# An 8-core decoder layer: the weights of dt are loaded from ScalarE's DMA queue instead of SyncE's

## The edit

The load of unit 0 leaves SyncE's queue. SyncE now issues x, then units 1, 2, 3 and on without it. ScalarE issues the same 512 KB into the same slot, as the sixth load of its queue, after a wait for the second half of x. The slot, the semaphore on which TensorE waits for unit 0, the bytes and the order of TensorE's work stay as they are.

```diff
@@ block.sync
             for h in range(2):
                 sp.dma_start(half(early, h), half(x_d, h)).then_inc([x_in, x_second][h], 16)
-            for u in (1, 0, *range(2, N_MIX)):
+            for u in range(1, N_MIX):
                 if u == PAR_AT:
                     for dst, src in ((par[:, CPG:], par_d[:, CPG:]), (gnw[:], gn_d)):
                         sp.dma_start(dst, src).then_inc(par_in, 16)
                 if u >= RAW:
 
                     free_raw(sp, u - RAW)
-                n = KD * P if u == 0 else UNIT
-                sp.dma_start(raw_slot(u)[:, 0:n], w_d[u, :, 0:n]).then_inc(w_in[u % RAW], 16)
+                sp.dma_start(raw_slot(u), w_d[u]).then_inc(w_in[u % RAW], 16)
@@ block.scalar
             act.dma_start(tri, const32[0:S, P:P + S]).then_inc(tri_in, 16)
+            act.wait_ge(x_second, 16)
+            act.dma_start(raw_slot(0)[:, 0:KD * P], w_d[0, :, 0:KD * P]).then_inc(w_in[0], 16)
             h_high(0)
             h_high(1)
```

## The program it belongs to

```python
# per batch row: x (112, 1024), ctx (375, 1024)
def _L0_attn_ref(x, norm_w, in_proj_w, conv_w, conv_b, dt_bias, A_log, Dp, gnorm_w, out_proj_w):
    h = x * rsqrt(mean(x * x) + EPS) * norm_w
    proj = einsum('bsd,od->bso', h, in_proj_w)
    gate = proj[..., :D_INNER]                      # 8192
    hBC = proj[..., D_INNER:D_INNER + CONV_DIM]     # 8192 + 2 * 1024
    dt = proj[..., D_INNER + CONV_DIM:]             # 128 heads
    hBC = silu(causal_conv(hBC, conv_w, conv_b))
    dt = softplus(dt + dt_bias)
    A_full = -exp(A_log)[None, None, :] * dt
    ...                                             # one chunk: M = (C B^T) * exp(segsum(A_full)); y = M (hid * dt) + D * hid
    yg = y * silu(gate)                             # then an RMS norm in 8 groups, times gnorm_w
    return x + einsum('bsd,od->bso', y, out_proj_w)

x = x + _L0_attn_ref(_layernorm(x), ...)
x = x + _L0_xattn_ref(_layernorm(x), ctx_4096)      # softmax(x ctx^T) ctx
x = x + _L0_ffn_ref(_layernorm(x), ...)             # routed scales around a sign(weight) product
```

## Where the time went without the edit

| | before |
|---|---|
| median of 3 runs | 401.8 us (400.58 to 414.87) |
| profiled execution: its time | 400.93 us |
| profiled execution: span of the slowest core | 399.1 us (cores 397.0 to 399.1) |
| PE busy | 383.2 us (96%) |
| DVE busy | 353.4 us (89%) |
| ACT busy | 334.7 us (84%) |
| DMA | 119.69 MB, mean 300 GB/s |
| chain that ended last | PE 65%; DMA 16%; ACT 7%; DVE 6% |

### One profiled run, no edit

How to read it: one execution, slowest core, us unless ns; L and a number is a source line. 1 busy time by engine, 2 the same in 40 slices (tenths; PEclk the granted TensorE clock), 3 DMA queues, 4 the chain that set the end, 5 groups by cost and what they waited for, 6 DMA issues and landing times.

```text
span 399.1 us, 6616 instructions; the slowest of 8 cores (397.0 to 399.1 us)
## 1 busy us (share of the span) xinstructions
PE 383.2 (96%) x2379; PEld 295.7 (74%) x2379; DVE 353.4 (89%) x546; ACT 334.7 (84%) x444; POOL 58.1 (15%) x73
## 2 busy tenths in 40 slices
PE   4888999999999989999999999999999999999996
PEld 4646787678777867778777877787777877777675
DVE  4388889899999989999999999999999999997475
ACT  2348999899999799998799879997899899877741
POOL 2121111110210121111111011011201400115400
PEclk9989999999999999999999999999999999999999
DMA  7999999999999999999999799998999899699401
GB/s 189 298 352 315 337 344 327 335 343 335 336 337 341 337 339 338 340 336 315 305 347 340 280 301 325 346 343 272 313 342 342 296 297 338 250 219 341 158 2 46
DMA packets 18324, 119.69 MB, mean 300 GB/s; under 512 B 2838, under 2 KB 3489, under 8 KB 4215
## 3 DMA queue, kind: packets, MB, share of 16 engines
q1 hardware_dynamic: 16994, 118.05, 89.4%
q0 software_dynamic: 864, 1.07, 1.2%
q10 hardware_dynamic: 434, 0.15, 0.2%
HBM read 118.62 MB, written 0.63 MB: 299 GB/s over the span
## 4 chain that ended last, share of the span: by engine, by line
PE 65%; DMA 16%; ACT 7%; DVE 6%; issue 4%; SPq 1%; DVEq 0%; ACTq 0%
PE proj L434 27%; PE acc L519 17%; DMA raw<-in_w 16%; PE t_pre L542 4%; PE y_ps L622 3%; PE proj L519 2%; ACT w_hi L943 1%; PE acc L896 1%; PE t_pre L415 1%; PE t_mix L597 1%; PE proj L828 1%; PE seg_ps L608 1%; DVE w_lo L1318 1%; PE y_ps L415 1%; DVE w_lo L1316 1%
## 5 line engine op out<-in xcount | busy, mean ns | idle before, releaser
L1318 DVE TENSOR_TENSOR w_lo<-raw,w_hi 128x2048 fp32r<-128x2048 f32 x48 | 108.2, 2285 | 1.6 <-ACT w_hi L945 1.6
L945 ACT CAST w_hi<-raw 128x2048 fp32r<-128x2048 f32 x48 | 91.3, 1912 | 3.5 <-DMA raw<-in_w 3.4
L434 PE MATMUL proj<-w_hi,h_hi 128*112 128x512 f32 x192 | 79.6, 415 | 0.0
L1308 DVE SCALAR_TENSOR_TENSOR w_lo<-raw,gnw,w_hi 128x1024 fp32r<-128x1024 f32 x64 | 79.0, 1290 | 0.2 <-ACT w_hi L936 0.2
L434 PE MATMUL proj<-w_lo,h_hi 128*112 128x512 f32 x192 | 75.6, 394 | 0.0
L434 PE MATMUL proj<-w_hi,h_lo 128*112 128x512 f32 x192 | 75.4, 393 | 0.0
L936 ACT ACTIVATE w_hi<-raw,gnw 128x1024 fp32r<-128x1024 f32 x64 | 70.0, 1148 | 0.8 <-DMA raw<-in_w 0.8
L1403 DVE SCALAR_TENSOR_TENSOR conv<-t_pre,par,conv 128x111 f32<-128x111 f32 (+2 forms) x240 | 59.6, 323 | 6.1 <-ACT conv L983 6.0
L388 POOL TENSOR_TENSOR skip<-hid,rows 112x512 f32<-112x512 f32 x16 | 21.3, 1334 | 191.0 <-ACT hid L997 191.0
L519 PE MATMUL acc<-w_hi,y_hi 128*112 128x512 f32 x112 | 45.7, 408 | 0.0
L519 PE MATMUL acc<-w_lo,y_hi 128*112 128x512 f32 x112 | 44.1, 394 | 0.0
(11 more groups left out here) (243 smaller groups left out, 600.8 us busy)
## 6 DMA issues: line engine op xcount, KB each, us to landing
raw<-in_w SPq DMA_DIRECT2D x108, 1024.0 KB, 16.8
raw<-in_ctx_t SPq DMA_DIRECT2D x1, 1504.0 KB, 16.9
raw<-in_ctx_n SPq DMA_DIRECT2D x1, 1500.0 KB
raw<-in_w SPq DMA_DIRECT2D x1, 512.0 KB, 11.8
decay<-in_x SPq DMA_DIRECT2D x2, 224.0 KB, 3.3
hid<-in_ffn_bias POOLq DMA_DIRECT2D x1, 448.0 KB, 10.5
out_x<-base SPq DMA_DIRECT2D x1, 224.0 KB, 2.4
out_x<-base SPq DMA_DIRECT2D x2, 112.0 KB, 1.8
```

Source lines behind the costliest of these rows:

```text
L434: mm = pe.matmul(dst, l[:, k, :], w(u)[:, cols(j)], start=first and j == 0 and n == 0, stop=last and j == len(k_tiles) - 1 and n == 2)
L945: nc.scalar.copy(hi_of(u)[:], raw_slot(u)).then_inc(hi_done, 1)
L1308: a = stt(lo_of(u)[:, c], raw_slot(u)[:, c], gnw[:, t:t + 1], hi_of(u)[:, c].bitcast(F32), ALU.mult, ALU.subtract)
L1318: tt(lo_of(u)[:], raw_slot(u), hi_of(u)[:].bitcast(F32), ALU.subtract).then_inc(lo_done, 1)
```

## Expected

The prediction took the stream of weights to bound the start, with unit 2's slip of about 1.2 us absorbed by later waits and loads. The sum was 0 us, giving 401.1 us, between 399.3 and 403.0 us.

## Measured

Slower: a run takes 1.5% more time than it did.

The changed kernel takes 408.1 us (median of 5 runs, 407.29 to 423.96), against 401.8 us before (median of 5 runs as well, 400.58 to 414.87). The ratio is 1.0149, with a 95% interval of 1.0125 to 1.0173: slower by about 6 us. The profiled execution's span is 406.3 us on its slowest core, core 3, where it was 399.1 us.

What follows compares the result with a forecast made beforehand.

Steps and rivals of the forecast that it cites:

- That the stream of weights binds the start and no bytes change: At the start, the weight stream's delivery up to about 137 us sets the end; the change removes no bytes.
- That unit 1 lands up to 2 us later, and units 0 and 1 together land when they did: Unit 0's 512 KB, worth 1.8 to 2.7 us, shares the DMA engines; unit 1 lands up to about 2 us after 10.5.
- That unit 2 and the rest wait about 1.2 us: On TensorE, unit 1 starts near 12.4 us, and unit 2, before at 17.63 us, starts about 1.2 us late.
- That what is left of the slip meets the DMA pieces of the chain and is absorbed: The slip meets the 1.89 us wait for unit 6, the rest the DMA piece from 55.49 us; sum at the end 0 us.
- The strongest way to the other side: In the first group, the later start shifts ScalarE's and VectorE's order, the 2 us aren't absorbed, and the kernel takes 403 us.
- The way to the faster side: A second queue fills the DMA hole of the first 10.5 us, at most 2.2 us, for 399 us.

## Afterwards

### Why the prediction was wrong

I forecast 401.1 us, within 399.3 to 403.0; it is 408.1 us. The main cause of the loss: the weights of dt reached TensorE at 21.73 us instead of 14.14 us, in front of everything else in its fixed order. It stood for 7.47 us, ran on at half clock for some 11 us more, and TensorE had little idle time left in which to make that up. With all weights back on SyncE's queue, but those of dt behind unit 4, so that they came at 22.6 us, the kernel lost 9.0 us on a chip on which the changed kernel, with dt from 21.3 us on, lost 6.3; with them on ScalarE's queue but early enough to lie ready behind unit 1, it lost 1.5 us. Over all kernels that kept TensorE's order and put nothing into the gap the loss follows the start of dt on core 3, whichever queue it came by: 2.6 us late cost 1.5 us, 3.4 us cost 3.6, 5.2 us cost 5.5, 7.2 us cost 6.3 and 8.5 us cost 9.0 (each loss against the kernel before on its chip, the lateness against 14.14 us).

**That the stream of weights binds the start and no bytes change: right on the bytes, and not enough.** The DMA engines moved 119.69 MB in both kernels and were busy in both. The time was lost on the other side: behind the load of dt the chain that ended last no longer goes through any load of weights, and TensorE alone makes 86% of that chain.

**That unit 1 lands up to 2 us later, and units 0 and 1 together land when they did: the step that failed first.** Unit 1 was not late (10.44 us against 10.48 before), and dt's weights were, by 7.6 us. I shared the bandwidth by bytes and took the two loads as equals, and left out that ScalarE issues unit 0 at 5.25 us, some 3 us later than SyncE had. The queues shared it by packets: from 9 to 12 us ScalarE's queue moved 114 packets for 0.04 MB while SyncE's moved 111 for 0.82 MB. Unit 0 stood in ScalarE's queue behind small loads with such packets, and landed 16.4 us after its issue. With it ahead of the first taps and the triangle in ScalarE's queue, dt started at 17.5 us, so those two account for about 4 of the 7.6 us of delay. The Trainium skill, "DMA: Bandwidth & Descriptors", section "Queues, rings and completion order", says that each DMA engine takes turns between the queues packet by packet. The trace agrees, as these equal counts show. The evidence stood in the trace of the kernel before:

```profile
const<-in_const ACTq DMA_DIRECT2D x1, 49.0 KB, 12.8
...
par<-in_par ACTq DMA_DIRECT2D x1, 25.0 KB, 9.5
```

On ScalarE's queue 49 KB (the triangle) took 12.8 us from issue to landing and 25 KB (the first taps) 9.5 us. Issued at 2.53 us, the triangle landed at about 15.3 us, and the new load stood behind it in the queue.

**That unit 2 and the rest wait about 1.2 us: mis-sized, and the clock was missing.** Unit 2 started at 26.96 instead of 17.63 us, 9.3 us late. Of this 7.6 us are the shift of dt. On top of it the clock fell during the wait, a term that the forecast had not at all: granted 0.50, that is 1.2 GHz, in every stretch from 20 to 32 us, and dt took 3.75 instead of 1.91 us, the rows 1.62 instead of 0.90, unit 2 6.71 instead of 3.69. The first transposes behind unit 3 came at 38.09 instead of 26.92 us, 11.2 us late. The Trainium skill, "TensorE: Matmul & The Clock Gate", Part 1, says that the low clock is the resting state and that activity lifts it; that agrees with a fall behind 7.47 us of standing. The size of this part differs between cores of one execution:

```profile
core 0: 403.1 us, clock 0.992
...
core 3: 406.3 us, clock 0.982
core 4: 403.3 us, clock 0.992
...
core 7: 403.7 us, clock 0.992
```

On all eight cores dt started between 21.1 and 22.0 us. The three that came back to full clock between 24 and 26 us took 403.1 to 403.7 us, the five others, which came back between 30 and 34 us, 404.7 to 406.3 us, and the slowest counts. In the four executions between 407.29 and 408.35 us every core with a mean clock of 0.992 took 402.7 to 403.7 us and every one with 0.982 or 0.983 took 404.2 to 406.6 us: the longer low clock goes with about 2 us, by comparison of cores. TensorE's busy time says the same: on core 3 it grew by 3.8 us and its idle time by 3.4, on core 4, one of the three, by 0.9 us (382.5 to 383.4) and 4.9 us. With 30 products that add no result put into the gap, the second group started 2.1 us earlier in the mean over the cores (54.2 against 56.3 us), but the time of that kernel did not differ from the changed one's (436.7 and 436.8 us), so a gain in the total is not shown.

**That what is left of the slip meets the DMA pieces of the chain and is absorbed: wrong in size.** I took the 22 and 17 us of loads in the chain as slack. They were links of the chain, in which TensorE went on working: on core 3 of the kernel before TensorE was idle for only 0.19, 0.12 and 1.23 us in the stretches from 80 to 100, 100 to 120 and 140 to 160 us, and not at all in 40 to 80 and 120 to 140 us. That is 1.5 us of idle time, and little more was made up: from the third group's start to the fifth's the kernel before took 180.44 - 93.04 = 87.4 us and the changed one 187.60 - 102.10 = 85.5 us, so 1.9 us were absorbed there, and from 9.7 us of delay at the second group 7.2 were left at the end, 2.5 us less. A smaller slip fared better: with the load of dt issued early on ScalarE's queue the cores were 2.1 us late in the mean at the second group, and the kernel lost 1.5 us. For a slip of the size that I had given it, the reasoning is not far off.

**The strongest way to the other side** was named as a reordering of the engines' work for 403 us. Its direction was right, not its mechanism: each engine's order is the same in both kernels, the arrival of dt's weights changed. The way to the faster side, a second queue that fills the hole of the first 10.5 us, did not show either: the DMA engines' share there was 0.80, after 0.79.

Open stays why unit 0's first packets moved only some 4 us after its issue even where it stood ahead of the two small loads, and why the 2 us that the kept clock was worth at the second group are not seen in the total.

### What to carry to other kernels

A second DMA queue is not a free lane: read from the page how long loads of this queue already take from issue to landing at that time, count the packets that stand ahead, and only then place a load that an in-order engine will wait for. What can absorb a delay is nearer to the idle time of the busiest engine (here 1.5 us idle, 2.5 us absorbed) than to the length of the DMA pieces in the chain. And an operand needed second must land second: here a load that came 3 to 8 us late cost about as much time as it was late.

### What the runs showed of the hardware

Two queues on the same engines moved equal numbers of packets, 111 and 114, 93 and 94, 68 and 66 in three stretches of 3 us, though the bytes differed twentyfold in the first. While ScalarE's 4 KB rows took turns with SyncE's 8 KB rows, from 15 to 18 us, the two together moved 0.73 MB, 244 GB/s; in the same 3 us of the kernel before one queue moved 0.92 MB. The lower rate goes with the shorter rows and not with the second queue: with the same 512 KB on SyncE's queue behind unit 3, that one queue moved 0.68 MB, 228 GB/s, from 15 to 18 us.

One execution brought its cores back to full clock at different times, three between 24 and 26 us and five between 30 and 34 us, behind gaps that ended within 1 us of each other, and their spans lay 1 to 3 us apart. The three had waited longest, 7.86 to 8.17 us, the five 6.69 to 7.76 us. And a gap of 2.68 us left one core at full clock where a gap of 2.02 us, in the same execution, put another at 0.50.
